# Layer 0 of a four-layer kernel recorded as one block, with a third of the products with C on GpSimd

## The chip, the cores and the metric

The program runs on all 8 cores of one Trainium2 chip, one image of the batch on each core, and the cores do not talk to each other. The metric is the device time in microseconds of the slowest core. Five engines of a core matter here: TensorE (PE), VectorE (DVE), ScalarE (ACT), GpSimd (POOL) and SyncE (SP), which only issues transfers. Each runs its own instructions strictly in the order in which they were recorded, and semaphores tie them together.

## What is computed

Four layers follow each other on an image of 192 channels and 48 x 48 pixels. Only layer 0, a selective scan, is touched. Cut to what matters (x_flat, or u, is the SiLU of a 3 x 3 depthwise convolution of the first half of the input projection):

```python
xp = jnp.einsum('bld,od->blo', x_flat, x_proj_w)
dt = jnp.einsum('blr,dr->bld', dt_low, dt_proj_w)
delta = jax.nn.softplus(dt + dt_proj_b)
deltaA = jnp.exp(delta[..., None] * A)
deltaBu = (delta * u)[..., None] * Bp[:, :, None, :]
def step(h, abc):
    a_t, b_t, c_t = abc
    h = a_t * h + b_t
    y = jnp.einsum('bds,bs->bd', h, c_t)
    return (h, y)
```

There are 384 inner channels (3 blocks of 128 partitions) and 16 states for each, so 48 scans over 2304 pixels. Then y + u*D goes through a layer norm, a gate SiLU(z), an output projection and an instance norm.

## The kernel before

**Pieces and pairs.** The 2304 pixels are cut into NT = 6 pieces of TT = 384. The states go in pairs: a step n is one pair of states of one block m of 128 channels, so a piece has 8 pairs x 3 blocks = 24 steps, and layer 0 has 144. A step's data are a tile of 128 x 2 x 384 in a ring `hw` of 10 slots (in the trace: arena, 128x768).

**One step** goes through four engines:

- SP brings B and C of the pair, spread over 128 partitions, into one of 3 buffers (`bc_load`, L788; in the trace b_and_c<-bc_scratch).
- GpSimd makes the product of delta_u and B into the slot (`inputs`, L802). Both inputs lie in SBUF.
- ScalarE makes the decays exp(delta A) into one of 3 PSUM banks (L808), one for each of the two states, and keeps the last column of the states (`keep`, L812).
- VectorE scans each state (`states`, L866: decay from PSUM, product from SBUF), and then multiplies both states with C in place (`outputs`, L872: both inputs in SBUF).
- TensorE adds the result into the piece's accumulator with an identity matrix (L918).

VectorE's part of this is written so that a step's product with C follows the scans of the next step:

```python
        for n in range(STEPS):
            yield n / END
            states(n)
            yield (n + .5) / END
            if n >= 1:
                outputs(n - 1)
        yield N / END
```

**What lies beside the scan of piece j.** `prepare` makes piece j+1: input projection (L638), copy to conv_in (L683), convolution with 9 taps per block (on TensorE L654; while piece 0 is scanned, two of the three blocks are on VectorE, L728 and L731), sigmoid and SiLU (L514 to L519, L737), x_proj and the write of B and C (L663, L698, L605), dt, softplus, delta (L671, L705 to L713, L746) and on GpSimd delta_u (L627). `finish` closes piece j-1: y (L1019), mean (L985), centring (L1024), squares (L1058), 1/std (L1063), gate (L999, L1029), norm (L1035), affine (L1074), and the gating on GpSimd (L1013), output projection and statistics (L1045).

**What sets the order.** Every stage is a generator that yields a due time before it records instructions. `merged` (L63) always lets the stage with the lowest due time record next, for each engine apart, so tables of due times (`PREPARE`, `FINISH`) fix the queue of each engine by hand. `together` (L226) records stages into one Block. Before, each piece has a Block of its own, and a Block ends with a barrier over all engines: each of them passes only when all have finished their part (in the trace the wait is named PEq L229, or POOLq L229). `opening` records eight Blocks for layer 0: one for what precedes the scan, six for the pieces, and one for the last `finish` and the instance norm. Two sets of semaphores take turns, one per Block.

## Time and profile before

| | |
|---|---|
| three runs | 1190.59, 1190.87, 1194.38 us; median 1190.87 |
| profiled execution | 1193.21 us, span 1191.2 us (core 4, the slowest; the cores' spans are 1172.9 to 1191.2) |
| preparation up to the first scan | 0 to 47.4 us |
| piece windows | 47.4, 152.6, 246.0, 343.9, 439.7, about 533, end 620.4 us |
| layers 1 to 3 | 620.4 to 1191.2 us |

The piece windows are read from the first instruction after each barrier. Busy time of an engine is the time in which an instruction of it runs, and that includes time in which the instruction is held up inside. The idle time in front of an instruction is listed apart, with what ended it.

### The profile page before, as it was taken

Reading aid. Unit: us, or ns where it says so; the run is one execution under the profiler, and the core shown is the slowest. Engines: PE = TensorE matmul, PEld = TensorE weight load, DVE = VectorE, ACT = ScalarE, POOL = GpSimd, SP = SyncE. Lnnn points to the kernel's source line nnn. Section 1 sums busy time; section 2 is a strip of 40 time slices with the busy share of each in tenths; the row PEclk is TensorE's granted clock in tenths of the full one; section 3 lists DMA queues with packets and bytes.
Section 4 is the critical chain, followed back from the end, with each engine's and each line's share of the span. In section 5 each row is a group of like instructions: output and inputs, shape, how many; then the busy total and the mean of one; then the engine's idle time right before and its main releaser. Section 6 shows DMA issues by size and latency. Waiting matters only on the chain. (4 is left out here: it accounts for less than half of the span.)

```text
span 1191.2 us, 12383 instructions; the slowest of 8 cores (1172.9 to 1191.2 us)
## 1 busy us (share of the span) xinstructions
PE 943.6 (79%) x4458; PEld 631.0 (53%) x4458; DVE 910.1 (76%) x1242; ACT 521.7 (44%) x1056; POOL 423.2 (36%) x235
## 2 busy tenths in 40 slices
PE   5375787876888787886775879997499689996998
PEld 2142344443344443433332554444399689996998
DVE  3499999999989989999985936774949993509533
ACT  3434536645635554645544325661254221113452
POOL 0354555666555637646721000001377700002100
PEclk9578698998888898997987868997699889998799
DMA  6333235332512222313401150211000000000001
GB/s 155 97 54 64 55 80 83 63 72 61 93 53 81 64 72 62 79 41 106 126 5 41 43 119 1 46 40 35 1 1 2 1 1 1 1 1 1 1 30 31
DMA packets 25038, 58.43 MB, mean 49 GB/s; under 512 B 4019, under 2 KB 10656, under 8 KB 24592
## 3 DMA queue, kind: packets, MB, share of 16 engines
q1 hardware_dynamic: 24978, 57.65, 21.3%
q8 instruction: 35, 0.57, 0.2%
q14 instruction: 25, 0.20, 0.1%
HBM read 52.04 MB, written 5.60 MB: 48 GB/s over the span
## 5 line engine op out<-in xcount | busy, mean ns | idle before, releaser
L802 POOL TENSOR_TENSOR arena<-delta_u,b_and_c 128x768 f32<-128x768 f32 x144 | 288.8, 2024 | 218.0 <-DMA b_and_c<-bc_scratch 177.7
L866 DVE TENSOR_TENSOR_SCAN arena<-psum,state,arena 128x384 f32<-128x384 f32 x288 | 274.9, 994 | 12.4 <-PEq L229 9.1
L918 PE MATMUL psum<-arena,ident 128*128 128x384 f32 x576 | 233.5, 539 | 48.3 <-DVE arena L872 48.1
L808 ACT ACTIVATE psum<-delta,A 128x384 f32<-128x384 f32 x288 | 165.3, 577 | 174.6 <-DVE arena L866 174.4
L872 DVE TENSOR_TENSOR arena<-arena,b_and_c 128x768 f32<-128x768 f32 x144 | 209.2, 1456 | 0.1
L918 PEld LDWEIGHTS psum<-arena,ident 128*128 128x128 f32 x576 | 113.2, 206 | 156.8 <-DVE arena L872 82.0
L2059 PE MATMUL psum<-arena,minus_weights 96*96 96x144 f32 x752 | 92.5, 286 | 0.7 <-ACT arena L1411 0.7
L2059 PEld LDWEIGHTS psum<-arena,minus_weights 96*96 96x96 f32 x752 | 92.2, 163 | 0.9 <-ACT arena L1411 0.9
L654 PE MATMUL psum<-conv_in,arena 128*128 128x384 f32 x144 | 56.3, 534 | 32.3 <-DVE u L737 23.3
L1346 POOL TENSOR_TENSOR arena<-arena,rows 96x1152 f32<-96x1152 f32 x8 | 21.4, 2673 | 162.2 <-DVE arena L1383 162.2
L1813 ACT ACTIVATE arena<-psum,fc1b 128x1104 f32<-128x1104 f32 (+1 forms) x50 | 59.2, 1184 | 45.0 <-PE psum L1777 45.0
L1525 PE MATMUL psum<-f_high,hidden_high 128*96 128x192 f32 x288 | 73.0, 253 | 3.8 <-POOL hidden_low L1569 2.9
L1461 POOL CAST f_high<-m 128x1152 fp32r<-128x1152 f32 (+1 forms) x2 | 3.0, 1498 | 197.1 <-DVE f1b L411 168.7
L1525 PE MATMUL psum<-f_high,hidden_low 128*96 128x192 f32 x288 | 72.7, 253 | 0.0
L1525 PE MATMUL psum<-f_low,hidden_high 128*96 128x192 f32 x288 | 72.7, 253 | 0.0
L1569 POOL TENSOR_TENSOR hidden_low<-hidden,hidden_high 128x384 fp32r<-128x384 f32 x36 | 57.7, 1627 | 21.1 <-ACT hidden_high L1542 20.6
L654 PEld LDWEIGHTS psum<-conv_in,arena 128*128 128x128 f32 x144 | 29.5, 211 | 56.6 <-issue 36.8
L638 PE MATMUL psum<-x_piece,w_in 96*128 96x384 f32 (+2 forms) x72 | 33.4, 600 | 31.1 <-PEq L229 14.5
L1931 DVE TENSOR_TENSOR arena<-arena 96x1152 f32<-96x1152 f32 x32 | 40.8, 1346 | 21.2 <-ACT arena L2017 19.9
L1434 PE MATMUL psum<-ident,arena 96*96 96x96 f32 x144 | 23.6, 354 | 39.8 <-DVE arena L1383 24.5
L812 ACT ACTIVATE state<-arena 128x2 f32<-128x2 f32 x144 | 29.3, 204 | 54.5 <-DVE arena L866 54.3
L1583 DVE TENSOR_TENSOR arena<-psum,arena 96x192 f32<-96x192 f32 x48 | 16.9, 352 | 43.4 <-PE psum L1525 43.0
(193 smaller groups left out, 1730.1 us busy)
## 6 DMA issues: line engine op xcount, KB each, us to landing
b_and_c<-bc_scratch SPq DMA_DIRECT2D x48, 768.0 KB, 7.3
transformed_weights<-in_wsed SPq DMA_DIRECT2D x1, 2304.0 KB, 12.5
arena<-in_x SPq DMA_DIRECT2D x1, 1728.0 KB, 14.7
spec_in_scratch<-arena SPq DMA_DIRECT2D x6, 288.0 KB, 3.5
out<-arena SPq DMA_DIRECT2D x6, 288.0 KB, 2.5
x_piece<-in_x SPq DMA_DIRECT2D x5, 324.0 KB, 7.8
arena<-spec_in_scratch SPq DMA_DIRECT2D x2, 612.0 KB, 8.4
m<-in_m SPq DMA_DIRECT2D x2, 576.0 KB
```

What stands on the lines that cost most here:

```text
L638: last = nc.tensor.matmul(bank(m)[:, 0:n_tok], k.t["w_in"][:, kc, m * 128:m * 128 + 128], piece.x[:, kc, off:off + n_tok], start=kc == 0, ...
L654: last = nc.tensor.matmul(bank(ND + third)[:, 0:TT].rearrange("p (r c) -> p r c", c=W), k.conv_diagonal(m, tap), k.xin[:, m, dy:dy + TR, d ...
L802: nc.gpsimd.tensor_tensor(k.hw[:, slot(of, n), :, :], of.du[:, m, :].unsqueeze(1).to_broadcast([128, 2, TT]), k.bc[:, bc_slot(of, p), 0, : ...
L808: nc.scalar.activation(decay_bank(i), of.delta[:, n % ND, :], ACT.Exp, scale=k.A[:, at:at + 1]).then_inc(sem, 1)
L866: nc.vector.tensor_tensor_scan(k.hw[:, slot(piece, n), sub, :], decay_bank(i), k.hw[:, slot(piece, n), sub, :], k.state[:, at:at + 1], ALU ...
L872: nc.vector.tensor_tensor(states_of, states_of, k.bc[:, bc_slot(piece, n // ND), 1, :, :], ALU.mult).then_inc(times_c, 1)
L918: last = nc.tensor.matmul(piece.acc[m][:, 0:TT], k.t["ident"][:], k.hw[:, slot(piece, n), sub, :], start=p == 0 and sub == 0, stop=p == NS ...
L1525: last = nc.tensor.matmul(down_bank(n), hid[ph][:, j % 2, m, w * 96:w * 96 + 96], w2[pw][:, m, :], start=m + i == 0, stop=m == NF - 1 and ...
L1569: engine.tensor_tensor(hid[1][:, j % 2, m, :], k.hid[:, n % UNSPLIT, :], hid[0][:, j % 2, m, :].bitcast(F32), ALU.subtract).then_inc(low, 1)
L1813: nc.scalar.activation(k.fh[:, n % 2, :, 0:cols], k.P[:, HIDDEN + 3 * (n % 2):HIDDEN + 3 * (n % 2) + TILES, 0:cols], ACT.Gelu, bias=k.t["f ...
L1931: engine.tensor_tensor(bit(dst[at], half), bit(src[at], 0), bit(src[at], 1), op).then_inc(done, 1)
L2059: last = nc.tensor.matmul(bank(n)[:, q * NW:q * NW + NW], k.wminus[:, kc, i ^ kk, mo * 96:mo * 96 + 96], k.cw[:, kc, i, :], start=m == 0, ...
```

## The change

1. The seven Blocks before the last `finish` become one. Semaphores that used to be fresh in each Block are now counted on across pieces (`Core.mark`, `Signal`), and where the barrier had kept order, a wait takes its place: on the accumulator's sums, on a PSUM bank that a stage has left, on the fetched piece, on the last use of the output tiles, on the loaded weights.
2. The scan becomes a class `Scan`, whose steps are numbered through all six pieces. The 48 products with C of block m = 2 go to GpSimd. It makes the product of pair P - 1 before the inputs of pair P + 1. B and C of pair P + 2 are loaded once VectorE and GpSimd have both finished with pair P - 1.
3. VectorE's queue is now three steps of scans (6 instructions), and then the two products with C that are left to it. All the tables of due times have new numbers.
4. GpSimd may run further ahead: its wait on VectorE's product of five steps ago (`LEAD`) is gone, and what holds it is the ring of 10 slots.

```diff
+class Signal:
...
+    def __init__(self, sem, base):
+        self.sem, self.base = sem, base
+
+    def at(self, n):
+        return self.sem, self.base + n
...
+    def mark(self, name, increments):
+
+        if name not in self.counted:
+            self.counted[name] = self.sems(1)[0], 0
+        sem, base = self.counted[name]
+        self.counted[name] = sem, base + increments
+        return Signal(sem, base)
...
+    def windows(self, *windows):
...
+        def program(name):
+            return lambda eng: (due for stages in windows for due in merged([st[name](eng) for st in stages if name in st]))
+
+        return {name: program(name) for name in ("sync", "tensor", "vector", "scalar", "gpsimd")}
...
-LAG = 3.5
-LEAD = 5
...
-        def outputs(n):
-            dve.wait_ge(kept, n + 1)
-            states_of = k.hw[:, slot(piece, n), :, :]
-            nc.vector.tensor_tensor(states_of, states_of, k.bc[:, bc_slot(piece, n // ND), 1, :, :], ALU.mult).then_inc(times_c, 1)
-
-        for n in range(STEPS):
-            yield n / END
-            states(n)
-            yield (n + .5) / END
-            if n >= 1:
-                outputs(n - 1)
-        yield N / END
-        if STEPS:
...
-        for n in range(AHEAD_INPUTS, STEPS):
-            yield max(0, n - LEAD) / END
-            if n % ND == 0:
-                bc_waited(pool, n // ND)
-            if n >= HW:
-
-                pool.wait_ge(summed, n - HW + 1)
-            if n > LEAD:
-
-                pool.wait_ge(times_c, n - LEAD)
-            inputs(piece, n, inp)
...
+BY_POOL = (2,) * 8
...
+def of_pool(n):
+
+    return n % ND == BY_POOL[n // ND % 8]
...
+STEPS = Dues(
+    load=(0.145, 0), first_load=(0.88, 0), first_decays=(0.99, 0), decays=(0.096, 0.26), scan=(0, 0.045),
+    times_c=(0.754, 0.112), pool_c=(0.054, 0), inputs=(0.237, 0), sum_0=(0.015, 0), sum_1=(0.05, 0),
+    sum_2=(0.278, 0))
...
+    def outputs(self, eng, engine, n, done):
...
+        if n < self.N * (NT - 1):
+            eng.wait_ge(self.kept, n + 1)
+        else:
+            eng.wait_ge(self.scanned, 2 * n + 2)
+        engine.tensor_tensor(self.hw(n), self.hw(n), self.k.bc[:, n // ND % BC, 1, :, :], ALU.mult).then_inc(done, 1)
...
+    def load(self, sp, P):
+
+        k = self.k
+        of, p = k.pieces[P // self.PAIRS], P % self.PAIRS
+        if p == 0:
+            sp.wait_ge(*of.bc_out.at(16))
+        if P >= BC:
+            last = ND * (P - BC) + ND - 1
+            sp.wait_ge(self.times_c, self.vector_until[last])
+            if self.pool_until[last]:
+                sp.wait_ge(self.pool_c, self.pool_until[last])
         src = of.bc.rearrange("(a s) n -> a s n", a=2)[:, 2 * p:2 * p + 2, :].unsqueeze(0)
...
+    def sums(self, pe, P):
+
+        k = self.k
+        of, p = k.pieces[P // self.PAIRS], P % self.PAIRS
+        for m in range(ND):
+            n = ND * P + m
+            yield STEPS(("sum_0", "sum_1", "sum_2")[m])
+
+            if of_pool(n):
+                pe.wait_ge(self.pool_c, self.pool_until[n])
+            else:
+                pe.wait_ge(self.times_c, self.vector_until[n])
+            if p == 0 and of.j > 0:
+
+                pe.wait_ge(*k.pieces[of.j - 1].y_done.at(m + 1))
...
+        def times_c(dve):
+            for P in pairs:
+                for m in range(ND):
+                    n = ND * P + m
+                    if not of_pool(n):
+                        yield (P % PAIRS + STEPS("times_c", m)) / PAIRS
+                        self.outputs(dve, nc.vector, n, self.times_c)
+
+        def vector(dve):
+            return merged([scans(dve), times_c(dve)])
+
+        def gpsimd(pool):
+            if j < 0:
+                yield 0
+                nc.gpsimd.memset(k.state[:], 0.0).then_inc(self.reset, 1)
+                for m in self.inputs(pool, 0):
+                    yield 1
+            for P in pairs:
+                yield (P % PAIRS + STEPS("pool_c")) / PAIRS
+                for n in range(ND * P - ND, ND * P):
+                    if n >= 0 and of_pool(n):
+                        self.outputs(pool, nc.gpsimd, n, self.pool_c)
+                if P + 1 < ALL:
+                    for m in self.inputs(pool, P + 1):
+                        yield (P % PAIRS + STEPS("inputs", m)) / PAIRS
...
+            if m == 0 and scanned is not None:
+                dve.wait_ge(scanned.summed, scanned.N * (j + 1))
+            if m == 0 and last is not None:
+                dve.wait_ge(*last.out_mm.at(2))
...
+    scan = Scan(k)
+    first = [fetch(k, ps[0], 0), setup_layer_0(k, ready), prepare(k, ps[0], ps[0].acc, ready=ready),
+             scan.window(-1, ready), load_weights(k, ready_later), fetch(k, ps[1], .5)]
+    ready_later["built"] = ready["built"]
+    second = [prepare(k, ps[1], work[:1], 1, ready, ps[0]), scan.window(0), setup_weights(k, work[1], ready_later),
+              fetch(k, ps[2], .5)]
+    windows = [first, second]
...
+        windows.append(streams)
+    k.together(k.windows(*windows))
```

VectorE at the start of the third piece, before: y of the ended piece (L1019), then two scans (L866, listed under the name of the instruction that they are coded in) and one product with C (L872) by turns, with the centring (L1024) between.

```order
L1019 SCALAR_TENSOR_TENSOR scan_y<-u,vec,psum 128x384 x3
L866 SCALAR_TENSOR_TENSOR arena<-psum,state,arena 128x384 x4
L872 TENSOR_TENSOR arena<-arena,b_and_c 128x768
L1024 TENSOR_TENSOR scan_y<-scan_y,psum 128x384
L866 SCALAR_TENSOR_TENSOR arena<-psum,state,arena 128x384 x2
L1024 TENSOR_TENSOR scan_y<-scan_y,psum 128x384 x2
L872 TENSOR_TENSOR arena<-arena,b_and_c 128x768
L866 SCALAR_TENSOR_TENSOR arena<-psum,state,arena 128x384 x2
L872 TENSOR_TENSOR arena<-arena,b_and_c 128x768
L866 SCALAR_TENSOR_TENSOR arena<-psum,state,arena 128x384 x2
L872 TENSOR_TENSOR arena<-arena,b_and_c 128x768
```

The same place in the changed kernel: L980 are the scans, L900 the products with C, L1135 is y, L1140 the centring, L785 the SiLU, L1145 the gate, L1151 the norm.

```order
L980 SCALAR_TENSOR_TENSOR arena<-psum,state,arena 128x384 x6
L900 TENSOR_TENSOR arena<-arena,b_and_c 128x768
L1135 SCALAR_TENSOR_TENSOR scan_y<-u,vec,psum 128x384 x3
L900 TENSOR_TENSOR arena<-arena,b_and_c 128x768
L980 SCALAR_TENSOR_TENSOR arena<-psum,state,arena 128x384 x6
L1140 TENSOR_TENSOR scan_y<-scan_y,psum 128x384 x3
L900 TENSOR_TENSOR arena<-arena,b_and_c 128x768 x2
L980 SCALAR_TENSOR_TENSOR arena<-psum,state,arena 128x384 x6
L785 SCALAR_TENSOR_TENSOR u<-psum,vec,delta 128x384
L900 TENSOR_TENSOR arena<-arena,b_and_c 128x768 x2
L980 SCALAR_TENSOR_TENSOR arena<-psum,state,arena 128x384 x2
L1145 TENSOR_TENSOR gates<-psum,gates 128x384
```

Scans now come six at a time, and the products with C two at a time right behind them, with the odd instruction of another stage between.

GpSimd's piece before, from the copy of the rows that the next piece shares (L618) to the inputs of the next piece:

```order
L618 COPY conv_in<-conv_in 128x3x100
L802 TENSOR_TENSOR arena<-delta_u,b_and_c 128x768 x13
L1013 TENSOR_TENSOR scan_y<-scan_y,gates 128x384
L802 TENSOR_TENSOR arena<-delta_u,b_and_c 128x768 x4
L1013 TENSOR_TENSOR scan_y<-scan_y,gates 128x384
L802 TENSOR_TENSOR arena<-delta_u,b_and_c 128x768 x4
L1013 TENSOR_TENSOR scan_y<-scan_y,gates 128x384
L627 TENSOR_TENSOR delta_u<-delta,u 128x1152
L802 TENSOR_TENSOR arena<-delta_u,b_and_c 128x768 x3
```

The same place in the changed kernel: L868 is the product with B, L900 the product with C.

```order
L662 COPY conv_in<-conv_in 128x3x100
L900 TENSOR_TENSOR arena<-arena,b_and_c 128x768
L868 TENSOR_TENSOR arena<-delta_u,b_and_c 128x768 x3
L900 TENSOR_TENSOR arena<-arena,b_and_c 128x768
L868 TENSOR_TENSOR arena<-delta_u,b_and_c 128x768 x3
L900 TENSOR_TENSOR arena<-arena,b_and_c 128x768
L868 TENSOR_TENSOR arena<-delta_u,b_and_c 128x768 x3
L900 TENSOR_TENSOR arena<-arena,b_and_c 128x768
L868 TENSOR_TENSOR arena<-delta_u,b_and_c 128x768 x3
L1125 TENSOR_TENSOR scan_y<-scan_y,gates 128x384
L900 TENSOR_TENSOR arena<-arena,b_and_c 128x768
```

Every third product with C now stands in GpSimd's queue, ahead of three products with B.

ScalarE in the changed kernel, in the third pair of that piece (L883 decays, L891 the kept column, L545 to L550 one sigmoid):

```order
L883 ACTIVATE psum<-delta,A 128x384
L891 ACTIVATE state<-arena 128x2
L883 ACTIVATE psum<-delta,A 128x384 x2
L891 ACTIVATE state<-arena 128x2
L883 ACTIVATE psum<-delta,A 128x384
L545 ACTIVATE delta<-psum,minus_conv_bias 128x384
L547 ACTIVATE delta<-delta 128x384
L550 ACTIVATE delta<-delta 128x384
L883 ACTIVATE psum<-delta,A 128x384
L891 ACTIVATE state<-arena 128x2
L883 ACTIVATE psum<-delta,A 128x384 x2
L891 ACTIVATE state<-arena 128x2
```

A whole sigmoid of three instructions stands between the decays of the pair's first step and those of its second, while VectorE scans six states in a row. Before, a product with C separated the scans of any two steps.

## Rows read from the trace of the kernel before

**Rows 1.** The page: the span, and busy time of each engine.

```profile
span 1191.2 us, 12383 instructions; the slowest of 8 cores (1172.9 to 1191.2 us)
...
PE 943.6 (79%) x4458; PEld 631.0 (53%) x4458; DVE 910.1 (76%) x1242; ACT 521.7 (44%) x1056; POOL 423.2 (36%) x235
```

**Rows 2.** Busy time of each engine in the windows of the pieces.

```profile
core 4: us, PE busy (x) PEld busy (x) DVE busy (x) ACT busy (x) POOL busy (x), PEclk, DMA share, GB/s
47.40:152.60 105.20, 70.34 (x150) 33.90 (x150) 98.86 (x100) 48.00 (x116) 49.86 (x27) 0.73 0.32 64
152.60:246.00 93.40, 74.42 (x210) 38.73 (x210) 88.89 (x91) 50.91 (x112) 57.10 (x30) 0.95 0.39 72
...
343.90:439.70 95.80, 79.17 (x210) 41.40 (x210) 90.78 (x91) 50.73 (x112) 54.90 (x30) 0.88 0.23 70
...
533.00:620.40 87.40, 61.40 (x144) 29.66 (x144) 85.20 (x90) 42.82 (x98) 45.40 (x25) 0.86 0.32 84
```

**Rows 3.** VectorE from 47 to 620 us, grouped: xcount | busy, mean ns | idle.

```profile
L866 DVE TENSOR_TENSOR_SCAN arena<-psum,state,arena 128x384 f32<-128x384 f32 x288 | 274.9, 994 | 12.4 <-PEq L229 9.1 <-POOL arena L802 2.2 <-ACT psum L808 0.9
L872 DVE TENSOR_TENSOR arena<-arena,b_and_c 128x768 f32<-128x768 f32 x144 | 209.2, 1456 | 0.1
L1035 DVE TENSOR_TENSOR scan_y<-scan_y,scan_rstd 128x384 f32<-128x384 f32 x15 | 19.7, 1313 | 0.0
L731 DVE SCALAR_TENSOR_TENSOR u<-conv_in,conv_w,u 128x384 f32<-128x384 f32 x16 | 13.4, 857 | 0.1
L1019 DVE SCALAR_TENSOR_TENSOR scan_y<-u,vec,psum 128x384 f32<-128x384 f32 x15 | 8.3, 608 | 10.7 <-PEq L229 10.7
L1029 DVE TENSOR_TENSOR gates<-psum,gates 128x384 f32<-128x384 f32 x15 | 8.1, 541 | 6.2 <-ACT gates L519 6.2
...
L746 DVE TENSOR_TENSOR delta<-delta_u,delta 128x1152 f32<-128x1152 f32 x5 | 6.8, 1358 | 4.7 <-ACT delta L713 4.7
...
L728 DVE TENSOR_SCALAR u<-conv_in,conv_w,vec 128x384 f32<-128x384 f32 x2 | 3.8, 1923 | 0.0
```

**Rows 4.** Two lines alone, ns shortest/median/longest: products with C (VectorE), with B (GpSimd).

```profile
L872 DVE TENSOR_TENSOR arena<-arena,b_and_c x144: 923/1021/2558, 51.1 to 617.1; 128x768 f32<-128x768 f32 x144
...
L802 POOL TENSOR_TENSOR arena<-delta_u,b_and_c x144: 1795/1812/2985, 41.8 to 601.1; 128x768 f32<-128x768 f32 x144
```

**Rows 5.** Timeline: start us, us, engine, line, operation; from 233 us.

```profile
233.91 2.62 POOL L627 TENSOR_TENSOR delta_u<-delta,u 128x1152 f32<-128x1152 f32 x1 [8.20 <-DVE delta L746]
...
236.65 6.58 POOL L802 TENSOR_TENSOR arena<-delta_u,b_and_c 128x768 f32<-128x768 f32 x3
...
239.55 4.50 DVE L872 TENSOR_TENSOR arena<-arena,b_and_c 128x768 f32<-128x768 f32 x2
```

**Rows 6.** Timeline from 199 us: one collision, and a product without one.

```profile
199.11 1.81 POOL L802 TENSOR_TENSOR arena<-delta_u,b_and_c 128x768 f32<-128x768 f32 x1
...
200.05 1.68 DVE L872 TENSOR_TENSOR arena<-arena,b_and_c 128x768 f32<-128x768 f32 x1
...
201.88 1.81 POOL L802 TENSOR_TENSOR arena<-delta_u,b_and_c 128x768 f32<-128x768 f32 x1 [0.96 <-PE psum L918]
...
204.02 0.92 DVE L872 TENSOR_TENSOR arena<-arena,b_and_c 128x768 f32<-128x768 f32 x1
```

**Rows 7.** Timeline of the first scans.

```profile
36.83 1.58 ACT L808 ACTIVATE psum<-delta,A 128x384 f32<-128x384 f32 x3
...
41.75 5.32 POOL L802 TENSOR_TENSOR arena<-delta_u,b_and_c 128x768 f32<-128x768 f32 x3 [40.42 <-DMA b_and_c<-bc_scratch]
...
47.42 3.74 DVE L866 TENSOR_TENSOR_SCAN arena<-psum,state,arena 128x384 f32<-128x384 f32 x4 [9.14 <-PEq L229]
...
56.91 1.93 DVE L866 TENSOR_TENSOR_SCAN arena<-psum,state,arena 128x384 f32<-128x384 f32 x2 [2.21 <-POOL arena L802]
```

**Rows 8.** What GpSimd waited for, 47 to 620 us: total, times, longest.

```profile
POOL arena L802 <- DMA b_and_c<-bc_scratch: 137.3, 33, 8.5
...
POOL arena L802 <- DVE arena L872: 35.8, 25, 5.8
```

**Rows 9.** What TensorE waited for, 47 to 620 us.

```profile
PE psum L918 <- DVE arena L872: 48.1, 32, 3.3
PE psum L654 <- DVE u L737: 23.9, 4, 9.4
PE psum L663 <- DVE u L737: 18.4, 4, 6.3
```

**Rows 10.** ScalarE, from the page: decays and kept columns.

```profile
L808 ACT ACTIVATE psum<-delta,A 128x384 f32<-128x384 f32 x288 | 165.3, 577 | 174.6 <-DVE arena L866 174.4
...
L812 ACT ACTIVATE state<-arena 128x2 f32<-128x2 f32 x144 | 29.3, 204 | 54.5 <-DVE arena L866 54.3
```

**Rows 11.** Transfers: xcount, KB each, us from issue to landing.

```profile
b_and_c<-bc_scratch SPq DMA_DIRECT2D x48, 768.0 KB, 7.3
```

More of the change, by code:

```diff
@@ L318, in load_weights @@
     rest = [name for name in LOADS if name not in FIRST]
+    ready["weights"] = (loaded, 16 * (len(rest) + len(k.set_up) + 1))
     def sync(sp):
@@ L546 @@
+    softplus=(0.813, 0), delta=(0.868, 0), delta_u=(0.786, 0), conv_span=0.322)
 FINISH = Dues(
-    sums=(0, 0), mean=(0, 0), centred=(0.075, 0.01), square=(0.165, 0.01), variance=(0.28, 0.01), rstd=(0.31, 0),
-    gate_proj=(0.33, 0.13), gate_sigmoid=(0.345, 0.17), gate=(0.38, 0.17), norm=(0.38, 0.17), affine=(0.41, 0.15),
-    gated=(0.4, 0.17), out_proj=(0.77, 0.06), out=(0.86, 0.08), statistics=(0.87, 0.08))
-def fetch(k, piece, ready, due):
-    loaded, = k.sems(1)
-    ready["piece"] = (loaded, 16)
+    sums=(0.1, 0), mean=(0.113, 0), centred=(0.208, 0), square=(0.188, 0), variance=(0.257, 0.007),
@@ L557, in sync, with fetch @@
+    rstd=(0.354, 0), gate_proj=(0.29, 0.089), gate_sigmoid=(0.341, 0.117), gate=(0.377, 0.123),
+    norm=(0.33, 0.156), affine=(0.395, 0.171), gated=(0.493, 0.141), out_proj=(0.798, 0.194), out=(0.829, 0.169),
+    statistics=(0.981, 0.026))
+def fetch(k, piece, due, replaced=None):
+    fetched = k.mark("fetched", 16)
+    piece.fetched = fetched
     def sync(sp):
         yield due
+        if piece.j:
+            sp.wait_ge(*fetched.at(0))
+        if replaced is not None:
+            sp.wait_ge(*replaced.z_mm.at(ND))
@@ L927, in gates @@
+def gates(k, piece, bank, to, vacated):
     nc = k.nc
@@ L978, in bank_free @@
             pe.wait_ge(*emptied[use - len(work)])
+        elif use == 0 and vacated is not None:
+            pe.wait_ge(*vacated)
     def tensor(pe):
         yield due("mean")
+        after(pe, ready, "built", "w_of")
+        bank_free(pe, MEAN)
         for m in range(ND):
-            pe.wait_ge(y_done, m + 1)
-            last = nc.tensor.matmul(bank(MEAN)[:, 0:TT], k.ones[:], y[:, m, :], start=m == 0, stop=m == ND - 1)
-        last.then_inc(mean_mm, 1)
+            pe.wait_ge(*y_done.at(m + 1))
+            made = nc.tensor.matmul(bank(MEAN)[:, 0:TT], k.ones[:], y[:, m, :], start=m == 0, stop=m == ND - 1)
+        made.then_inc(mean_mm.sem, 1)
         for m in range(ND):
@@ L2132 @@
 CUTS = (0, 7, 10, 12)
-def piece_streams(k, j, work, n_pe=1):
-    ended, scanned, coming, later = (k.pieces[n] if 0 <= n < NT else None for n in range(j - 1, j + 3))
-    streams = []
-    if ended is not None:
-        streams.append(finish(k, ended, work[:1]))
-    if coming is not None:
-        streams.append(prepare(k, coming, work[-1:], n_pe))
-    streams.append(scan(k, scanned, ended, coming))
-    if later is not None:
-        streams.append(fetch(k, later, {}, .5))
-    return streams
 def opening(k):
```

494 lines of the change are left out of this document (264 added, 230 removed).

## The prediction

> **What bounds the kernel now.** I read the page first, then the busy times by piece, then VectorE's groups, and last the timeline where two engines meet.
>
> The page says that no engine is busy throughout [rows 1], which is a mean over four layers. By pieces it reads otherwise: in a window of 93 to 98 us VectorE is busy 89 to 92, TensorE 74 to 79, ScalarE 51 and GpSimd 55 to 57 [rows 2]. VectorE bounds layer 0; the last 570.8 us are not touched.
>
> VectorE's busy time is not all work. A product with C takes 0.923 us at its shortest, 1.456 in the mean and 2.558 at its longest [rows 3, 4]. The timeline shows what stretches it. At 199.11 GpSimd starts a product with B of 1.81 us. VectorE's product with C starts at 200.05 and takes 1.68, so it ends 0.81 after GpSimd's. The one at 204.02 meets nothing and takes 0.92 [rows 6]. Instructions with one input in PSUM are not stretched: the gate takes 0.541, while the norm, of the same shape but with two SBUF inputs, takes 1.313 [rows 3]. So a VectorE instruction with two SBUF inputs and a GpSimd product exclude each other, and the later one waits. The waiting inside the products is 144 x 0.533 = 77 us, and inside the norms 15 x 0.77 = 12.
>
> In the Trainium skill, the page "SBUF — State Buffer", section "Who interferes with whom", says that a VectorE instruction with two SBUF inputs contends with a GpSimd one that reads SBUF, and that the second to start blocks fully. The rows above agree. The page "Perfetto Trace Analysis", section "Optimizing Scalar/DVE Operations", warns that moving work between these two engines may therefore not help; what that would mean here is the rival "the port takes it back".
>
> **The products that move.** Before, a piece costs VectorE 24 x 1.456 = 34.9 us of products. Afterwards it makes 16, each 0.923 plus a wait that the trace does not show, because GpSimd is busier. Two estimates of this wait:
>
> - By share. GpSimd is busy 57.1 of 93.4 and 54.9 of 95.8 us [rows 2], 0.59 of the time. It takes on 8 products a piece at 1.81 (the nearest row, same shape and also two SBUF inputs [rows 4]), 14.5 us, so 70.5 of a window of about 87: 0.81. The wait grows with the share, 0.533 x 0.81/0.59 = 0.73.
> - By place. VectorE's two products now stand together behind six scans, which end when GpSimd's own product with C can start (once ScalarE has kept the column). The first meets nothing, GpSimd takes the gap, and the second waits for a whole GpSimd instruction. The longest wait seen is 2.558 - 0.923 = 1.635, so the mean is 0.82. Such an alternation is seen where two products stand together: 4.50 us for two, while GpSimd takes 6.58 for three [rows 5].
>
> I take 0.78, between them. Its bounds are 0 (no product meets GpSimd) and 1.635 (each waits for a whole one). A product then costs 1.70, sixteen 27.2, and a piece saves 7.7: **-46 us** over six.
>
> The other instructions with two SBUF inputs wait longer in the same ratio, 0.78/0.533 = 1.46. The norms' 12 us of waiting become 17, the taps' (16 x about 0.25, and two at 1.92 instead of about 0.5 [rows 3]) 7 become 10: **+8**.
>
> **The barriers.** y waits for the barrier 10.7 us in five places [rows 3], of which 1.9 is the last, which stays: **-8.8**. The order across a border hardly changes, and what takes the barrier's place (y after the sums of the ended piece) is short, since TensorE's last sums follow the products directly.
>
> The first scan starts at 47.42, though the decays are there at 38.4 and GpSimd's first product from 41.75 + 1.81 = 43.6 [rows 7]. Only the barrier holds it, since it also waits for GpSimd's third product (41.75 + 5.32 = 47.07). Without it: **-3.8**. B and C of the second pair are then loaded together with the first, and not after the barrier, so the wait of 2.21 at 56.91 [rows 7] goes: **-2.2**.
>
> **The new order on ScalarE.** Scans come at 0.94 each (3.74 for four [rows 7]). A decay takes 0.577, a kept column 0.204 [rows 10], and three banks hold decays. In a bare burst, ScalarE needs 6 x 0.577 + 3 x 0.204 = 4.1 us in 5.6, so it keeps up. In the third pair a sigmoid (three instructions, about 1.7 us priced as decays) stands in the burst. The sixth decay is then ready at about 1.9 + 0.3 + 0.6 + 1.7 + 0.6 = 5.1 us, and is wanted at 4.7. That is 0.4 a piece: **+3** with some slips elsewhere. Between 0 and, if every pair slips by 0.5, 24.
>
> **GpSimd and the loads.** GpSimd's product with C stands ahead of its inputs, in order, and the load of B and C waits for it. A pair takes about 87/8 = 10.9 us. The load of pair P + 1 goes out when VectorE and GpSimd have done pair P - 2, which is at the start of pair P - 1 or a little later, and lands 7.3 us after [rows 11]. Three products take 3 x 1.81 plus a collision, to about 13.5 us after that start, and are wanted at 21.8. GpSimd's time, 70.5 of 87, fits. Today it mostly waits for these transfers, 137 us, and for VectorE 36 [rows 8], so it has the room. I cost this at nothing; what hides it is the scan of a whole pair. If that cover is gone, GpSimd is the bound, with 32 x 1.81 = 58 us, some 13 of its other work and waits of its own, still under 87. At the end the last product with C is GpSimd's and VectorE's second waits for it: **+1**.
>
> **TensorE** is asked for the same instructions, 74 to 79 us a piece [rows 2], in 87. Its gaps are mostly waits for VectorE: 48.1 us for products, 23.9 and 18.4 for the SiLU, which frees its one bank [rows 9]. These shrink as VectorE gets faster. Cost 0; if not, it is the second rival.
>
> **Sum.** -46 + 8 - 8.8 - 3.8 - 2.2 + 3 + 1 = -49. The profiled span 1191.2 becomes 1142, its execution 1193.2 becomes 1144. The median of the runs lies 2.3 under the profiled time, so 1142.
>
> **The rivals.**
>
> - *GpSimd and VectorE pass each other* (wait under 0.5). ScalarE often keeps the third column late, behind a sigmoid or softplus, and GpSimd's product then falls into the next scans, which have their decay in PSUM and wait for nobody. 0.1 us of wait is 16 x 6 x 0.1 = 9.6 us. At 0.3: 1142 - 46 = 1096. Against it: GpSimd is busy four fifths of the time.
> - *Another chain holds the windows* (TensorE's single banks, ScalarE's sigmoids inside bursts). For it: TensorE at 77 of 87. Then the four middle windows lose only their barriers. The gain is 14.8 of the barriers and first waits plus about 7 in the first and the last window: 29, so 1162.
> - *The port takes it back* (wait over 1.1). The two engines' two-input instructions, laid end to end in a window, are 32 x 1.81 + 13 of GpSimd, 16 x 0.923 and some 3 of VectorE: 89 us against 87. That is near; for me speaks that the two overlap by 0.1 at each change [rows 6]. At 1.1 the time is 1173. From a wait of 0.78 + 49/96 = 1.29 on, the change loses, and at 1.635 the time is 1142 + 82 = 1224: slower. By the Trainium skill's warning above, the time would lie from 1173 up.
> - *Nothing happens*: other waits close every gap, 1188 to 1194.
>
> **How the numbers follow.** VectorE bound, wait 0.5 to 1.1, 1115 to 1173: 0.62. Passing each other, under 1115: 0.10. Another chain, 1155 to 1170: 0.13. Port, over 1173: 0.13 (0.05 to 1187, 0.02 within 0.3%, 0.06 above). Nothing: 0.02. The range reaches to where 2 in 10 are outside, mainly from the first and the last of the rivals: 1106 to 1172. 0.3% (3.6 us) is about what can be told from no change. Faster 0.90, same 0.04, slower 0.06.
>
> **What would show it.** In the changed profile: 96 products with C on VectorE with a mean near 1.70, and 48 on GpSimd near 1.8 to 2.0; middle windows of about 86 to 87 us; first scan near 43.7; no waits at the borders; VectorE busy over 95% of layer 0. A mean near 2.2, or VectorE idle ahead of scans behind GpSimd or ScalarE for over 5 us a piece, would make the prediction wrong, and so would a TensorE that is busy throughout a window.

## The result, and the profile after

The changed kernel takes 1146.3 us (median of four runs, 1144.1 to 1162.5). Its ratio to the kernel before is **0.9612, interval 0.9585 to 0.9639**: 46 us less, where 49 less were predicted (1142, range 1106 to 1172). All ratios are of undisturbed runs (of the four here the one of 1162.5 is left out, as four of its cores were granted a lower clock, 0.846 to 0.864) to those of the kernel before on the same chip. The profiled execution took 1147.2 us, with a span of 1145.5 on core 6.

First the page, beside [rows 1]: VectorE has 48 instructions fewer and 51 us less busy time, GpSimd 48 more and 95 us more.

```profile
span 1145.5 us, 12297 instructions; the slowest of 8 cores (1132.0 to 1145.5 us)
...
PE 931.0 (81%) x4458; PEld 630.8 (55%) x4458; DVE 859.0 (75%) x1194; ACT 513.4 (45%) x1032; POOL 518.6 (45%) x283
```

Then busy time by window, beside [rows 2]; a window runs from the first scans of a piece to those of the next, and the last one to the last y.

```profile
core 6: us, PE busy (x) PEld busy (x) DVE busy (x) ACT busy (x) POOL busy (x), PEclk, DMA share, GB/s
45.70:147.00 101.30, 57.60 (x138) 29.04 (x138) 95.80 (x92) 46.71 (x116) 66.09 (x35) 0.75 0.33 59
147.00:231.00 84.00, 75.14 (x212) 39.65 (x212) 79.11 (x84) 49.95 (x112) 71.59 (x38) 0.94 0.42 85
231.00:318.10 87.10, 77.34 (x211) 40.24 (x210) 79.86 (x83) 49.89 (x112) 73.10 (x40) 0.90 0.34 77
...
488.20:572.20 84.00, 59.54 (x150) 30.48 (x148) 80.89 (x81) 40.36 (x74) 64.88 (x36) 0.88 0.33 78
```

The middle windows fell from 93 to 98 us to 83 to 87. The first did not shrink: on this same core it had 101.9 before. VectorE, once busy 95% of a middle window, is now busy 92 to 94%, so it waits more, and TensorE stands at 89% of its window. To see what these hold, VectorE's groups from 42 to 580 us, beside [rows 3] (core 4; core 6 before is within 3 us of it in each group):

```profile
L980 DVE TENSOR_TENSOR_SCAN arena<-psum,state,arena 128x384 f32<-128x384 f32 x288 | 268.7, 991 | 21.5 <-ACT psum L883 12.5 <-POOL arena L868 8.5
L900 DVE TENSOR_TENSOR arena<-arena,b_and_c 128x768 f32<-128x768 f32 x96 | 145.9, 1548 | 0.0
L1151 DVE TENSOR_TENSOR scan_y<-scan_y,scan_rstd 128x384 f32<-128x384 f32 x16 | 21.6, 1353 | 3.1 <-ACT scan_rstd L1181 3.1
L779 DVE SCALAR_TENSOR_TENSOR u<-conv_in,conv_w,u 128x384 f32<-128x384 f32 x16 | 18.4, 1174 | 0.1
L1135 DVE SCALAR_TENSOR_TENSOR scan_y<-u,vec,psum 128x384 f32<-128x384 f32 x18 | 9.9, 602 | 3.1 <-PEq L257 3.1
...
L1145 DVE TENSOR_TENSOR gates<-psum,gates 128x384 f32<-128x384 f32 x15 | 8.2, 550 | 3.5 <-ACT gates L550 3.5
...
L794 DVE TENSOR_TENSOR delta<-delta_u,delta 128x1152 f32<-128x1152 f32 x5 | 6.8, 1356 | 13.1 <-ACT delta L761 13.1
```

The products with C fell from 209.2 to 145.9 us, the waits for barriers from 9.1 + 10.7 to 3.1. In their place stand waits for ScalarE: 12.5 ahead of scans (decays) and 13.1 ahead of delta (softplus). The 3.1 ahead of the norm are not new. They stand behind the last y, in the part that follows layer 0's scan, where the kernel before has them too, past the end of [rows 3]:

```profile
627.87 1.50 DVE L1035 TENSOR_TENSOR scan_y<-scan_y,scan_rstd 128x384 f32<-128x384 f32 x3 [3.10 <-ACT scan_rstd L1065]
```

And GpSimd's two kinds of product, over the same stretch:

```profile
L868 POOL TENSOR_TENSOR arena<-delta_u,b_and_c 128x768 f32<-128x768 f32 x144 | 285.8, 2012 | 43.7 <-DMA b_and_c<-bc_scratch 43.1
L900 POOL TENSOR_TENSOR arena<-arena,b_and_c 128x768 f32<-128x768 f32 x48 | 104.9, 2185 | 94.0 <-ACT state L891 80.8 <-DVE arena L980 13.2
```

GpSimd no longer waits for transfers in mid layer: 42.5 of the 43.1 us are the first one, where [rows 8] had 137.3 in 33 places. Ahead of its own products with C it waits 80.8 us for ScalarE to keep the column. The timeline shows what that does to VectorE, once without that wait and once with it:

```profile
172.41 4.17 DVE L900 TENSOR_TENSOR arena<-arena,b_and_c 128x768 f32<-128x768 f32 x2
...
173.25 2.52 POOL L900 TENSOR_TENSOR arena<-arena,b_and_c 128x768 f32<-128x768 f32 x1
...
184.02 1.79 DVE L900 TENSOR_TENSOR arena<-arena,b_and_c 128x768 f32<-128x768 f32 x2
185.28 2.21 POOL L900 TENSOR_TENSOR arena<-arena,b_and_c 128x768 f32<-128x768 f32 x1 [2.21 <-ACT state L891]
```

At 172 us GpSimd is ready at once. It starts between VectorE's two products, they take 4.17 us together, and the second has waited for the whole of GpSimd's, as the estimate "by place" had it. At 184 us GpSimd stands waiting for the column, VectorE passes with 1.79 for both, and most of GpSimd's falls beside the SiLU and the gate behind them, which have an input in PSUM. Others fall beside scans, whose decay is in PSUM. Half of the 96 products take 1.045 us or less, so the second case is common enough to bring the mean to 1.548.

### The profile page after: what moved, and what is told of

Same layout as the page of the kernel before. It is cut to its first block and busy times, and to the rows that moved or that the text cites. A ratio compares the mean times of both kernels' runs of the same rounds, so it can differ in the third digit from the quotient of the medians.

```text
span 1145.5 us, 12297 instructions; the slowest of 8 cores (1132.0 to 1145.5 us)
## 1 busy us (share of the span) xinstructions
PE 931.0 (81%) x4458; PEld 630.8 (55%) x4458; DVE 859.0 (75%) x1194; ACT 513.4 (45%) x1032; POOL 518.6 (45%) x283
## 5 line engine op out<-in xcount | busy, mean ns | idle before, releaser
L868 POOL TENSOR_TENSOR arena<-delta_u,b_and_c 128x768 f32<-128x768 f32 x144 | 285.8, 2012 | 43.7 <-DMA b_and_c<-bc_scratch 43.1
L980 DVE TENSOR_TENSOR_SCAN arena<-psum,state,arena 128x384 f32<-128x384 f32 x288 | 268.7, 991 | 21.5 <-ACT psum L883 12.5
L932 PE MATMUL psum<-arena,ident 128*128 128x384 f32 x576 | 224.3, 533 | 43.6 <-DVE arena L900 35.8
L883 ACT ACTIVATE psum<-delta,A 128x384 f32<-128x384 f32 x288 | 164.4, 574 | 119.7 <-DVE arena L980 119.5
L932 PEld LDWEIGHTS psum<-arena,ident 128*128 128x128 f32 x576 | 116.1, 207 | 144.5 <-DVE arena L900 53.2
L900 POOL TENSOR_TENSOR arena<-arena,b_and_c 128x768 f32<-128x768 f32 x48 | 104.9, 2185 | 94.0 <-ACT state L891 80.8
L900 DVE TENSOR_TENSOR arena<-arena,b_and_c 128x768 f32<-128x768 f32 x96 | 145.9, 1548 | 0.0
L683 PE MATMUL psum<-x_piece,w_in 96*128 96x384 f32 (+2 forms) x72 | 34.1, 611 | 33.8 <-ACT conv_in L728 26.5
L699 PE MATMUL psum<-conv_in,arena 128*128 128x384 f32 x144 | 51.3, 487 | 2.9 <-DVE u L785 1.9
L1643 PEld LDWEIGHTS psum<-f_high,hidden_high 128*96 128x96 f32 x288 | 48.0, 167 | 4.5 <-POOL hidden_low L1687 3.0
```

Source lines behind the costliest of these rows:

```text
L699: made = nc.tensor.matmul(bank(ND + third)[:, 0:TT].rearrange("p (r c) -> p r c", c=W), k.conv_diagonal(m, tap), k.xin[:, m, dy:dy + TR, d ...
L868: k.nc.gpsimd.tensor_tensor(self.hw(n), of.du[:, m, :].unsqueeze(1).to_broadcast([128, 2, TT]), k.bc[:, P % BC, 0, :, :], ALU.mult).then_i ...
L883: k.nc.scalar.activation(self.decay_bank(i), of.delta[:, n % ND, :], ACT.Exp, scale=k.A[:, at:at + 1]).then_inc(self.decay, 1)
L900: engine.tensor_tensor(self.hw(n), self.hw(n), self.k.bc[:, n // ND % BC, 1, :, :], ALU.mult).then_inc(done, 1)
L932: made = k.nc.tensor.matmul(of.acc[m][:, 0:TT], k.t["ident"][:], self.hw(n)[:, sub, :], start=p == 0 and sub == 0, stop=p == self.PAIRS - ...
L980: nc.vector.tensor_tensor_scan(states, self.decay_bank(i), states, k.state[:, at:at + 1], ALU.mult, ALU.add).then_inc(self.scanned, 1)
```

## The experiments

All are made from the changed kernel. "Us" is the ratio times 1191.2, the median before; "product" is VectorE's mean for a product with C, in us, and "decay wait" what its scans waited for decays in layer 0.

| kernel | ratio | interval | us | product | decay wait |
|---|---|---|---|---|---|
| before | 1 | | 1191 | 1.456 | 0.9 |
| changed | 0.9612 | 0.9585 to 0.9639 | 1145 | 1.548 | 12.5 |
| e1 all products on VectorE | 1.0223 | 1.0172 to 1.0273 | 1218 | 1.662 (e12) | 11.3 (e12) |
| e7 half as many moved | 0.9884 | 0.9815 to 0.9952 | 1177 | 1.615 | 8.5 |
| e9 half as many more moved | 0.9680 | 0.9605 to 0.9756 | 1153 | 1.575 | 51.2 |
| e2 moved products cut short | 0.9420 | 0.9388 to 0.9453 | 1122 | 1.185 | 27.6 |
| e3 with barriers | 0.9746 | 0.9718 to 0.9774 | 1161 | 1.537 | 27.8 |
| e4 decays early | 0.9908 | 0.9873 to 0.9942 | 1180 | 1.497 | 14.3 |
| e11 decays a little earlier | 0.9685 | 0.9633 to 0.9738 | 1154 | 1.671 | 14.4 |
| e5 products between the scans | 0.9723 | 0.9676 to 0.9770 | 1158 | 1.634 | 23.2 |
| e6 first product of a pair moved | 0.9901 | 0.9875 to 0.9927 | 1179 | 1.627 | 34.8 |
| e8 delta later | 0.9636 | 0.9568 to 0.9703 | 1148 | 1.563 | 24.7 |
| e13 the order table of before | 1.0070 | 1.0039 to 1.0101 | 1200 | 1.526 | 75.7 |

**What are the moved products worth?** e1 leaves them on VectorE, in the new block and the new order.

```diff
-BY_POOL = (2,) * 8
+BY_POOL = (None,) * 8
```

> The one block and the new order as they are, but all 144 products with C on VectorE. If the moved products are what the change gains: VectorE gets 48 products back, its product time goes from 146 to about 210 us, less some waiting elsewhere, so 1190 to 1210 us. If the block and the order made most of the gain: 1146 to 1165 us.

It came out at 1.0223, 1218 us, above the 1190 to 1210 expected. Block and order alone lose 2.2%; with the products moved they gain 3.9%. So in this order the move is worth 73 us, more than one and a half times the whole change. e12 is the same kernel once more, for its trace.

> The same kernel as the one with all 144 products on VectorE, for a trace at the full TensorE clock. Theory 'place sets the wait more than GpSimd's share': GpSimd has the same 144 products with B as in the kernel before (wait there 0.53 us), but VectorE's products stand elsewhere; product mean 1.15 to 1.35 us, so that the loss against before (ratio 1.022) must come from waits of the scans and delta for ScalarE of over 50 us. Rival 'share sets it': product mean 1.45 to 1.50 us as before, with waits of 40 us or less. Time 1215 to 1225 us by both.

It took 1222.7 us. Both expectations of the product were too low; it took 1.662 us (VectorE in layer 0). The waits for ScalarE are 30 us and not over 50, so the loss against before is mostly in the products (234.0 for 209.2).

```profile
L980 DVE TENSOR_TENSOR_SCAN arena<-psum,state,arena 128x384 f32<-128x384 f32 x288 | 268.2, 990 | 22.4 <-ACT psum L883 11.3 <-POOL arena L868 10.6
L900 DVE TENSOR_TENSOR arena<-arena,b_and_c 128x768 f32<-128x768 f32 x144 | 234.0, 1662 | 8.5 <-ACT state L891 8.5
```

The kernel before has the same 144 products on each engine, in 209.2 us [rows 3]: there a product follows the two scans of the next step, here three stand together behind six, in the stretch in which GpSimd makes its three. So the new order makes collisions *more* likely. Its timeline shows one such stretch:

```profile
201.09 3.41 DVE L900 TENSOR_TENSOR arena<-arena,b_and_c 128x768 f32<-128x768 f32 x2
...
201.77 6.87 POOL L868 TENSOR_TENSOR arena<-delta_u,b_and_c 128x768 f32<-128x768 f32 x3 [2.45 <-DMA b_and_c<-bc_scratch]
...
204.95 2.03 DVE L900 TENSOR_TENSOR arena<-arena,b_and_c 128x768 f32<-128x768 f32 x1
```

Three products take 5.44 us where three alone take 2.77. From e12 to the changed kernel VectorE's products fall by 234.0 - 145.9 = 88 us. By the means, 44 are the work itself (48 x 0.923), 35 the waits that the moved ones take along (48 x 0.74), and the rest, some 10, that each of the 96 that stay waits 0.63 in place of 0.74. Why these wait less no run takes apart.

**Is it linear?** e7 moves 24 instead of 48.

```diff
-BY_POOL = (2,) * 8
+BY_POOL = (2, None) * 4
```

> GpSimd makes 24 of the 48 products (those of every second pair), VectorE the other 24. If each moved product is worth the same, the time lies half way between 1146 and the 1220 of the kernel with all on VectorE: 1178 to 1188 us. If the port takes back more of the second half than of the first: 1150 to 1170.

0.9884, 1177 us: half way between 1218 and 1145, within its interval. Then 72, in e9:

```diff
-    return n % ND == BY_POOL[n // ND % 8]
+    return n % ND == 2 or n % (2 * ND) == ND + 1
```

> 72 of the 144 products with C on GpSimd instead of 48 (one more in every second pair), all else as in the changed kernel. No products there gave about 1220 us, 24 gave 1181, 48 gave 1146: some 35 to 39 us for each 24. Theory 'each moved product is worth the same while GpSimd has room': another 24 x 0.92 us of VectorE time saved, 1115 to 1130 us, VectorE's wait per product at most 0.7 us. Rival 'the port or a full GpSimd takes it back': GpSimd was already busy 66 to 75 of 84 us in a window and three more products of 2.2 us a piece fill it, so the scans wait for GpSimd's products with B by over 25 us (8.5 now), VectorE's product passes 1.75 us (1.548 now), and the time is 1145 to 1175 us. I take the rival at 6 in 10.

1153 us, no gain, as the rival had it, but not by its reason. VectorE:

```profile
L980 DVE TENSOR_TENSOR_SCAN arena<-psum,state,arena 128x384 f32<-128x384 f32 x288 | 269.1, 992 | 61.1 <-ACT psum L883 51.2 <-POOL arena L868 9.5
L900 DVE TENSOR_TENSOR arena<-arena,b_and_c 128x768 f32<-128x768 f32 x72 | 112.1, 1575 | 0.0
```

The product hardly got dearer (1.575, expected over 1.75), and the scans wait for GpSimd 9.5 us (expected over 25). VectorE does save 34 us of products. It then waits 39 us more for decays. The port did not take the gain back; late decays of ScalarE did, though it is busy only 192 of 343 us there (147 to 490). What makes them late is found below, at e13.

**What do the moved products cost VectorE?** e2 leaves out all but two columns of each of the 48 (its output is not the product there).

```diff
-        engine.tensor_tensor(self.hw(n), self.hw(n), ...
+        part = slice(0, 2 if of_pool(n) else TT)
+        engine.tensor_tensor(self.hw(n)[:, :, part], self.hw(n)[:, :, part], ...
```

> Left out: GpSimd's 48 products with C shrink from 384 columns to 2 (the output is then not the reference's). Theory of the port: GpSimd's share falls from about 0.83 to 0.65 and a VectorE product waits 0.45 us in place of 0.625, and the norms and taps less too: 1120 to 1132 us. If those products cost VectorE nothing: 1144 to 1148. If they were the whole of the waiting: about 1085.

The time was in the range (1122), the waiting was not. VectorE:

```profile
L982 DVE TENSOR_TENSOR_SCAN arena<-psum,state,arena 128x384 f32<-128x384 f32 x288 | 268.8, 991 | 34.4 <-ACT psum L883 27.6 <-POOL arena L868 6.4
L901 DVE TENSOR_TENSOR arena<-arena,b_and_c 128x768 f32<-128x768 f32 x96 | 111.0, 1185 | 0.0
```

A product waits 0.26 us in place of 0.63, while GpSimd is busy about as much as in the kernel before, where it waits 0.53. Scaling the wait by GpSimd's share, the first estimate of the prediction, is therefore no model of it: what stands beside the products has a large part in it. And of the 35 us that the products lost, 15 came back as waits for decays.

**What is the block worth?** e3 gives each window its own block, one `nc.Block()` per window, with the same instructions in the same order.

```diff
-    k.together(k.windows(*windows))
+    k.one_block_each(windows)
```

> Only the barriers come back: the same recording order on each engine, but each piece in a Block of its own. By my sum the barriers and the first wait are worth 8.8 + 3.8 = 12.6 us less what the wait at the first pair adds: 1155 to 1161 us. If waits at the borders only moved: 1146 to 1149. If running ahead over a border is what GpSimd lives on: over 1165.

1161, at the upper end of the range expected and 16 us more than the changed kernel, twice the 8.8 of the prediction's step. VectorE:

```profile
L1011 DVE TENSOR_TENSOR_SCAN arena<-psum,state,arena 128x384 f32<-128x384 f32 x288 | 269.5, 995 | 43.5 <-ACT psum L914 27.8 <-PEq L259 15.2
```

The scans wait 15.2 us at barriers, and 27.8 us for decays in place of 12.5. But most of the 15.2 is the first scan, which waits 8.5 us for GpSimd in the changed kernel:

```profile
DVE arena L1011 <- PEq L259: 15.2, 6, 10.0
```

The five borders between pieces cost 5.2 us at the barrier itself, and the larger part of the price is the 15.3 us more for decays. (With the first scan and its second pair the prediction had 14.8 for all that the block does. The sum is close, but it had all of it at the barriers.)

**Does the late kept column let the engines pass each other, and can the waits for ScalarE be had back?** e4 and e11 put the decays, and with them the kept columns, earlier in ScalarE's row; e8 puts delta later in VectorE's.

```diff
-    ... decays=(0.096, 0.26), ...
+    ... decays=(0.01, 0.045), ...      (e4)
+    ... decays=(0.08, 0.2), ...        (e11)
-    ... delta=(0.862, 0), ...
+    ... delta=(0.879, 0), ...          (e8, PREPARE)
```

> ScalarE's three groups of decays and kept columns come right behind each other in each pair, ahead of the other stages' work. Theory that a late kept column lets GpSimd's product slip out of VectorE's way: the VectorE product's mean rises from 1.55 to about 1.75 us (+19), the scans' 12.5 us of waiting for decays go: 1148 to 1158 us. If the late decays are a pure loss and the meeting does not depend on them: 1130 to 1138 us.

> The changed kernel with the decays of a pair due at 0.08 and 0.20 later each, between the changed kernel's 0.096 and 0.26 and the fully early 0.01 and 0.045 (which gave 1182 us). Theory 'ScalarE's queue has one best order, near the one of the change': waits for delta and the gates rise by a part of what the early order cost, 1148 to 1165 us. Rival 'a little earlier is better, the scans stop waiting for decays (12.5 us) before the finish and prepare chain is late': 1136 to 1143 us, and the scans' wait for decays below 7 us.

> Only the place of the delta instruction on VectorE changes, from ahead of the last pair's scans to behind its first step, so that VectorE does not wait 3.1 to 3.6 us for the softplus in four pieces. If that wait is on the path: 1134 to 1139 us. If delta_u and the next piece's inputs on GpSimd come late in its place: 1144 to 1150.

e4 was 1180, slower than either theory. GpSimd's wait for the column fell from 80.8 to 35.2 us, yet VectorE's product got no dearer (1.497): a late column alone is not what keeps the mean low. What it cost is in VectorE's groups, delta at 21.7 (13.1), gates at 11.5 (3.5) and the SiLU:

```profile
L785 DVE SCALAR_TENSOR_TENSOR u<-psum,vec,delta 128x384 f32<-128x384 f32 x13 | 8.0, 613 | 14.4 <-ACT delta L550 14.4
```

That one waited 0.0 in the changed kernel. e11 is 1154, in the range of its theory, with 14.4 us of decay wait and a product of 1.671. GpSimd waits 56.8 us for the column there. Columns waited for 35.2, 56.8 and 80.8 us go with products of 1.497, 1.671 and 1.548, so these runs show no rule that ties one to the other. e8 took the wait for delta away whole and got nothing (0.9636 against 0.9612, intervals overlapping):

```profile
L980 DVE TENSOR_TENSOR_SCAN arena<-psum,state,arena 128x384 f32<-128x384 f32 x288 | 269.3, 991 | 32.8 <-ACT psum L883 24.7 <-POOL arena L868 7.6
...
L794 DVE TENSOR_TENSOR delta<-delta_u,delta 128x1152 f32<-128x1152 f32 x5 | 10.4, 2077 | 0.0
```

The 13.1 us went into 12.2 more ahead of the scans, and delta itself, with two SBUF inputs, takes 2.077 in place of 1.356, as an instruction does that meets GpSimd.

**Other places for the products.** e5 puts VectorE's products between the scans again, each behind the scans of the next step as before, and spreads the decays to fit. e6 moves the first product of a pair to GpSimd and not the third.

```diff
-    ... decays=(0.096, 0.26), scan=(0, 0.045), times_c=(0.754, 0.112), ...
+    ... decays=(0.1, 0.333), scan=(0, 0.333), times_c=(0.5, 0.333), ...      (e5)
-BY_POOL = (2,) * 8
+BY_POOL = (0,) * 8      (e6)
```

> GpSimd keeps its 48 products and the block stays one, but VectorE makes a product with C between the scans again (and ScalarE's decays are spread to fit). If the meeting of the two engines depends on GpSimd's share alone: the VectorE product keeps its mean of 1.55 us and the time is 1143 to 1153, less the scans' waits for decays. If the pairing of two products behind six scans is what keeps the wait low: the mean goes to 1.7 to 1.8 us and the time to 1160 to 1175.

> GpSimd makes the products of block 0, VectorE those of blocks 1 and 2; all else stays. The column of block 0 is kept early, so if the late kept column is what holds GpSimd, its 81 us of waiting for ScalarE shrink to under 30. If that lets GpSimd's product fall under the scans: VectorE's mean 1.35 us, 1125 to 1140 us. If only the number of moved products counts: 1143 to 1150.

e5 is 1158, between the two ranges, and its interval touches both; its product (1.634) lies between the two theories as well, and the decay wait is 23.2. So with the products moved the new places of scans, products and decays are worth some 13 us. e6 missed both: at 1179 it loses three quarters of the change's gain with the same number of products moved. GpSimd's wait for the column did fall, from 80.8 to 30.2 us, but that bought nothing. No single wait explains the 34 us; against the changed kernel VectorE's groups add up to it: decays +22, products +8 (154.1 for 145.9), the column ahead of its own products +7, taps +3, gates +2.5, norms -7, the first scan -1.

**The order of the other work.** e13 keeps block, split and the places of scans and products, and gives the preparation of pieces 2 to 5 its order table of before. (e10, the same for the finish of a piece, gave no result: with the old table there the engines' queues wait for each other in a circle. So what the new order of the finish is worth stays open.)

```diff
-    in_proj=(0.032, 0.037), conv_in=(0.029, 0.039), conv=(0.121, 0.161), sigmoid=(0.267, 0.175), ...
+    in_proj=(0.08, 0.06), conv_in=(0.05, 0.02), conv=(0.15, 0.18), sigmoid=(0.29, 0.18), ...
```

> The changed kernel with the order table of before for the preparation of pieces 2 to 5 (conv, silu, x projection, dt, softplus, delta), everything else as changed; the same work. Theory 'the order of ScalarE's and VectorE's work around the scans decides, and each engine takes back in waits what another table saves': delta comes due earlier in the row (0.83 instead of 0.862), and with it the wait for it; waits of VectorE for ScalarE of 40 to 60 us in layer 0 instead of 28, 1155 to 1180 us. Rival 'the products on GpSimd and the missing barriers carry it alone, the table is neutral': 1143 to 1150 us with the same waits as the changed kernel.

**1.0070: with that one table the kernel is 0.7% slower than before.** 55 us hang on it, more than the whole gain, and both theories missed it. VectorE:

```profile
L980 DVE TENSOR_TENSOR_SCAN arena<-psum,state,arena 128x384 f32<-128x384 f32 x288 | 270.0, 994 | 86.2 <-ACT psum L883 75.7 <-POOL arena L868 10.1
L900 DVE TENSOR_TENSOR arena<-arena,b_and_c 128x768 f32<-128x768 f32 x96 | 143.7, 1526 | 0.0
```

The products save all that they save in the changed kernel. The scans then wait 63 us more for decays. Why the decays are late, ScalarE's waits from 147 to 490 us tell (total, times, longest), first of e13, then of the changed kernel:

```profile
ACT conv_in L728 <- PE psum L683: 61.9, 9, 10.0
```

```profile
ACT conv_in L728 <- PE psum L683: 9.5, 9, 2.2
```

ScalarE stands at the copy of the input projection (L683), with the decays behind it in its queue. The timeline of e13 shows the ring that this closes:

```profile
163.23 0.49 ACT L728 ACTIVATE conv_in<-psum 128x384 f32<-128x384 f32 x1 [5.91 <-PE psum L683]
163.62 0.58 ACT L883 ACTIVATE psum<-delta,A 128x384 f32<-128x384 f32 x1
164.12 0.20 ACT L891 ACTIVATE state<-arena 128x2 f32<-128x2 f32 x1
...
164.23 1.93 DVE L980 TENSOR_TENSOR_SCAN arena<-psum,state,arena 128x384 f32<-128x384 f32 x2 [4.34 <-ACT psum L883]
164.40 1.80 POOL L900 TENSOR_TENSOR arena<-arena,b_and_c 128x768 f32<-128x768 f32 x1 [3.76 <-ACT state L891]
...
166.25 2.82 PE L932 MATMUL psum<-arena,ident 128*128 128x384 f32 x4 [3.06 <-POOL arena L900]
...
168.86 1.93 PE L683 MATMUL psum<-x_piece,w_in 96*128 96x384 f32 x4
170.83 0.49 ACT L728 ACTIVATE conv_in<-psum 128x384 f32<-128x384 f32 x1 [6.03 <-PE psum L683]
...
171.83 2.83 DVE L980 TENSOR_TENSOR_SCAN arena<-psum,state,arena 128x384 f32<-128x384 f32 x3 [5.67 <-ACT psum L883]
```

Read downwards: the copy ends, the decay and the kept column behind it follow, the scan starts 4.34 us late. The kept column lets GpSimd's product start, 3.76 late; TensorE's sum waits 3.06 for it; the next input projection stands behind the sum, the next copy waits 6.03 for that, and the next scan is 5.67 late. In the kernel before, with this table but the old places, all products on VectorE and a block per piece, the same copy waited 12.7 us from 147 to 490. The changed kernel has the three input projections of this piece close together, with one sum between them that waits for GpSimd:

```profile
148.66 1.46 PE L683 MATMUL psum<-x_piece,w_in 96*128 96x384 f32 x4
150.99 1.56 PE L932 MATMUL psum<-arena,ident 128*128 128x384 f32 x4 [0.87 <-POOL arena L900]
152.38 1.46 PE L683 MATMUL psum<-x_piece,w_in 96*128 96x384 f32 x4
154.42 1.56 PE L683 MATMUL psum<-x_piece,w_in 96*128 96x384 f32 x4 [0.58 <-ACT conv_in L728]
```

The same copy is what is late in the two runs above that lost to decays, over the same stretch, first e6 and then e9:

```profile
ACT conv_in L728 <- PE psum L683: 26.8, 12, 7.2
```

```profile
ACT conv_in L728 <- PE psum L683: 36.8, 12, 7.7
```

From the changed kernel to e6, e9 and e13 this wait grows by 17, 27 and 52 us, and the scans' wait for decays in that stretch (7.3 in the changed kernel) by 25, 36 and 55. So, as far as the traces tell, the ring stands behind most of the late decays of all three. It is read from them, not tested: e13 changes a whole table, and no run moves the input projection alone.

## Why the prediction was right, and where its steps were off

The time (1142 against 1146) holds, and so does the mechanism in the main: VectorE's products with C are what the change shortens, and the windows became 83 to 87 us (86 to 87 predicted). That the number is so close is luck: two terms are mis-sized by 17 us each, and they cancel. Step by step:

- **The products, -46.** Measured -63 (209.2 to 145.9). The wait was 0.63 us, and neither "by share" (0.73; shown wrong by e2, where the share is that of before and the wait half) nor "by place" (0.82) holds as a mean; "by place" describes the collisions that do occur (4.17 us for two), but the engines pass each other in others (1.79 for two), so the rival "pass each other", which asked for a wait under 0.5, came about in part. Of the signs named, the product was to be near 1.70 (1.548), GpSimd's 1.8 to 2.0 (2.185), and VectorE busy over 95% of layer 0; it was busy 494 of 526.5 us, 94%.
- **The other two-input instructions, +8.** Taps +5.0 us, where 3 were priced, in the first window. The same 15 norms rose from 1.313 to 1.406 us, a wait of 0.86 for 0.77 and not in the ratio assumed: +1, where 5 were priced.
- **The barriers, -8.8.** y's waits fell by 7.6. e3 shows that all the block does is worth 16, against 14.8 in the three steps that it carries, but by decays more than at the barriers.
- **First scan, -3.8 and -2.2.** The first scan came at 43.15 us on the core that had 47.42 [rows 7]: -4.3. That core was the latest before. On core 6 it came at 45.73 where it had 45.11, and over the eight cores the mean went from 46.1 to 44.5, so -1.5. Without the barrier the scan waits for GpSimd's first product, and that for the first B and C (42.51 us on core 6, up to 43.84). The second pair's wait is gone, as forecast. But the first window as a whole gained nothing: its products fell by 6.6 us (31.1 to 24.5 on core 6), while the taps rose by 5.9, and its scans waited 5.2 for decays. One of these waits is ScalarE's turn at a weight that TensorE had not made:

```profile
71.55 0.33 ACT L377 ACTIVATE w_out_fuse<-psum 128x192 f32<-128x192 f32 x1 [6.96 <-PE psum L414]
...
72.38 1.92 DVE L980 TENSOR_TENSOR_SCAN arena<-psum,state,arena 128x384 f32<-128x384 f32 x2 [3.22 <-ACT psum L883]
```

- **The new order on ScalarE, +3.** This is the step that failed. Waits for decays and for delta came to 25.6 us where 5.6 stood before [rows 3]: +20, near the upper bound of 24, and 8 of them at delta, for which the sum had no term. I priced the instructions that stand in a burst, as if they were ready when their turn comes. In the changed kernel's trace, one of them waits for TensorE (17.5 us at the x projection alone in the middle windows) with decays behind it. e13 shows how large this can be, 55 us for one table. (VectorE's idle time ahead of scans, 21.0 us or 3.5 a piece, stayed under the 5 that the prediction named as a sign of being wrong.)
- **GpSimd and loads, 0.** Right in mid layer; 8.5 us ahead of scans, once, at the start. Its product with C took 2.185 us, not 1.8 to 2.0.
- **TensorE, 0.** Its instruction count and time did not bound a window, but it is in the ring above, which a count can't show.

The rival "the port takes it back" is not seen at 48 nor at 72 moved products. By the Trainium skill, "Perfetto Trace Analysis", section "Optimizing Scalar/DVE Operations", moving work between these two engines might not help; here it helped by 73 us in one order, and the trace shows why it can: GpSimd's product can lie under scans, whose decay is in PSUM, and neither is stretched. The one at 56.23 us, beside six scans, took 1.80 us, and the scans' mean is 0.991, where it was 0.994 before. "Another chain holds the windows" is what e9 and e13 ran into; in the changed kernel it is held off by the table for the preparation, as e13 shows. The prediction gave it 1162 and 0.13, at a price (only the barriers are won) that e13 shows as too mild: a chain can cost more than the change gives.

Balance for VectorE, core 4 before against core 6 after: products -63, barriers -17 (9.1 + 10.7 to 3.1, scans and y), taps and norms +6, GpSimd ahead of the first scan +6 (8.5 against 2.2), ScalarE +20, gate -3: -51. The last y came 48 us earlier (620.4 to 572.2), so 3 us stay unaccounted for, and what follows it took 2.5 us longer, which makes the -46 of the span.

## What to carry to other kernels

Price a moved instruction three times: its work, the collisions that it takes along, and the queue positions that it makes depend on another engine. When work goes to another engine, list who waits for its result, and what stands behind that waiter on its in-order queue; if the chain returns to the engine that must feed the moved work, the order of everything else has to change with it. Split and order have to be judged together: here block and order without the split were slower than before (1.022), the split with one old order table was too (1.007), and all together gave 0.961.
